# A routing probability that goes through a DRAM table instead of a second one-hot product

### What does this kernel compute?

```python
idx = jnp.argmax(probs, axis=-1)
prb = jnp.take_along_axis(probs, idx[:, None], axis=1)[:, 0]
one_hot = jax.nn.one_hot(idx, E, dtype=jnp.float32)
pos = (jnp.cumsum(one_hot, axis=0) * one_hot).sum(-1).astype(jnp.int32) - 1
kept = pos < C
buf = jnp.zeros((E, C, D), dtype=h.dtype).at[idx, pos_safe].set(x, mode='drop')
hmid = jax.nn.relu(jnp.einsum('ecd,edf->ecf', buf, w1) + b1[:, None, :])
ybuf = jnp.einsum('ecf,efd->ecd', hmid, w2) + b2[:, None, :]
y_tok = ybuf[idx, pos_g] * (prb * kept)[:, None]
```

### What was edited?

The second copy of `at_block` is gone, with the ScalarE operations that make it and half of the columns of the products in `psP`. Each step stores its 500 probabilities by token to a DRAM table `prob_rows` (one more transfer on SP, after the step's other ones). In the third stage GpSimd gathers, after the four token gathers of a group, four columns of probabilities with the same indices; ScalarE waits for them ahead of the scaling.

```diff
-            at_block = sb2("at_block", [T, J, 2, NB])
+            at_block = sb2("at_block", [T, J, NB])
...
+                    sp.wait_ge(s_place, NPLACE * (s + 1))
+                    passed(sp, s_sp_passed)
+                    sp.dma_start(prob_rows[bass.ds(s * TS, TS), :].rearrange("(p j) w -> p (j w)", j=J), prb[:, :])\
+                      .then_inc(s_prob_out, 16)
                     if ahead > 1 and isinstance(s, int) and s == NS - 3:
                         first_expert()
...
                 def hots(s, j):
...
-                    act.activation(at_block[:, j, 1, :], away[:, j, T3:T3 + NB], ACT.Relu, bias=prb[:, j:j + 1],
-                                   scale=nprb[:, j:j + 1]).then_inc(s_at_ready, 1)
...
-                    act.activation(nprb[:, :], prb[:, :], ACT.Copy, scale=-1.0).then_inc(s_away, 1)
...
+                    dve.wait_ge(s_prob_out, 16 * s)
                     nc.vector.reciprocal(prb[:, :], lsum[:, :]).then_inc(s_place, 1)
...
-                nc.vector.tensor_copy(prob[:, :], psP[0:T3, NB:2 * NB])
...
-                        ins = nc.tensor.matmul(psP[0:T3, 0:2 * NB], at_row[:, j, :],
-                                               at_block[:, j, :, :].rearrange("p n b -> p (n b)"),
+                        ins = nc.tensor.matmul(psP[0:T3, 0:NB], at_row[:, j, :], at_block[:, j, :],
...
+                    for j in range(J):
+                        pool.indirect_dma_start(out=prob[:, slot, j:j + 1], out_offset=None, in_=prob_rows,
+                                                in_offset=bass.IndirectOffsetOnAxis(ap=at[:, j:j + 1], axis=0),
+                                                bounds_check=N - 1, oob_is_err=False).then_inc(pr_in[slot], 16)
...
+                nc.gpsimd.memset(prob[:, :, :], 0.0).then_inc(s_prob0, 1)
+                pool.wait_ge(s_prob0, 1)
...
                     if pair == 0:
+                        act.wait_ge(pr_in[slot], 16 * J * used)
...
-                        ins = act.activation(ys[:, j, :], yb[:, j, :], ACT.Copy, scale=prob[:, bass.ds(J * (n - 1) + j, 1)])
+                        ins = act.activation(ys[:, j, :], yb[:, j, :], ACT.Copy, scale=prob[:, slot, j:j + 1])
```

More of the change, by code:

```diff
@@ L83, in gps_layer @@
     NB = E * ROWS // T3
+    prob_rows = nc.dram_tensor("prob_rows", [N, 1], F32, kind="Internal").ap()
     base = ExitStack()
@@ L135, in gps_layer @@
         base_b = sb("base_b", [1, J * E], BF16)
-        prob = sb("prob", [T3, NB])
         s_pool_passed = sem_in(base, "s_pool_passed")
@@ L673, in gps_layer @@
             prb = sb2("prb", [T, J])
-            nprb = sb2("nprb", [T, J])
             away = sb2("away", [T, J, T3 + NB])
             at_row = sb2("at_row", [T, J, T3])
-            at_block = sb2("at_block", [T, J, 2, NB])
+            at_block = sb2("at_block", [T, J, NB])
             listed_f = sb2("listed_f", [T3, NB])
@@ L729, in gps_layer @@
             s_place = sem_in(ph, "s_place")
+            s_prob_out = sem_in(ph, "s_prob_out")
+            s_sp_passed = sem_in(ph, "s_sp_passed")
             s_away = sem_in(ph, "s_away")
@@ L735, in gps_layer @@
             idx_in = [s_idx0, s_idx1]
-            NATT, NPR, NLG, NROUTE, NPLACE, NAWAY = 7, 3, 3, 11, 4, 9
+            NATT, NPR, NLG, NROUTE, NPLACE, NAWAY = 7, 3, 3, 11, 4, 8
             def over_steps(eng, step):
@@ L795, in _ @@
                     sp.wait_ge(x_out[par], 32 * (NS // 2 + (1 - par)))
+                sp.wait_ge(s_prob_out, 16 * NS)
             @block.gpsimd
@@ L841, in hots @@
                        .then_inc(s_at_ready, 1)
-                    act.activation(at_block[:, j, 0, :], away[:, j, T3:T3 + NB], ACT.Relu,
+                    act.activation(at_block[:, j, :], away[:, j, T3:T3 + NB], ACT.Relu,
                                    bias=tok_all[:, bass.ds(s * J + j, 1)], scale=ntok_all[:, bass.ds(s * J + j, 1)])\
                        .then_inc(s_at_ready, 1)
-                    act.activation(at_block[:, j, 1, :], away[:, j, T3:T3 + NB], ACT.Relu, bias=prb[:, j:j + 1],
-                                   scale=nprb[:, j:j + 1]).then_inc(s_at_ready, 1)
                 q_copy(0)
@@ L880, in one_hots @@
                     act.wait_ge(s_perm_mm, s)
-                    act.wait_ge(s_at_ready, 3 * J * s)
-                    act.activation(nprb[:, :], prb[:, :], ACT.Copy, scale=-1.0).then_inc(s_away, 1)
+                    act.wait_ge(s_at_ready, 2 * J * s)
                     passed(act, s_act_passed)
@@ L1058, in place @@
                     dve.wait_ge(s_route, NROUTE * s + 10)
-                    dve.wait_ge(s_at_ready, 3 * J * s)
+                    dve.wait_ge(s_at_ready, 2 * J * s)
                     nc.vector.tensor_scalar(blk[:, :], slotf[:, :], 1.0 / T3, 0.5 / T3 - 0.5, ALU.mult, ALU.add)\
@@ L1103, in _ @@
                 for j in range(J):
-                    for n, v in enumerate((tok_all[:, (NS - 1) * J + j:(NS - 1) * J + j + 1], prb[:, j:j + 1])):
-                        nc.vector.tensor_scalar(at_block[:, j, n, :], upto[:, T3:T3 + NB], blk[:, j:j + 1], v,
-                                                ALU.is_equal, ALU.mult).then_inc(s_at_ready, 1)
+                    nc.vector.tensor_scalar(at_block[:, j, :], upto[:, T3:T3 + NB], blk[:, j:j + 1],
+                                            tok_all[:, (NS - 1) * J + j:(NS - 1) * J + j + 1],
+                                            ALU.is_equal, ALU.mult).then_inc(s_at_ready, 1)
                 dve.wait_ge(s_perm_mm, NS)
                 nc.vector.tensor_tensor(listed_f[:, :], psP[0:T3, 0:NB], keep[:, :], ALU.mult).then_inc(s_perm_set, 1)
-                nc.vector.tensor_copy(prob[:, :], psP[0:T3, NB:2 * NB])
                 dve.wait_ge(s_perm_set, 1)
@@ L1216, in listed @@
                     for j in blocks:
-                        pe.wait_ge(s_at_ready, 3 * J * s + (3 * (j + 1) if j < J - 1 and not last else 3 * J))
-                        ins = nc.tensor.matmul(psP[0:T3, 0:2 * NB], at_row[:, j, :],
-                                               at_block[:, j, :, :].rearrange("p n b -> p (n b)"),
+                        pe.wait_ge(s_at_ready, 2 * J * s + (2 * (j + 1) if j < J - 1 and not last else 2 * J))
+                        ins = nc.tensor.matmul(psP[0:T3, 0:NB], at_row[:, j, :], at_block[:, j, :],
                                                start=isinstance(s, int) and s == 0 and j == 0, stop=last and j == J - 1)
@@ L1305, in gps_layer @@
             to_i = sb3("to_i", [T3, 2, J], I32)
+            prob = sb3("prob", [T3, ST, J])
             psX = [ps_in(ph, f"psX3{c}", [P, 512]) for c in range(KC)]
@@ L1319, in gps_layer @@
             s_xr_in3 = sem_in(ph, "s_xr_in3")
+            s_pr_in0 = sem_in(ph, "s_pr_in0")
+            s_pr_in1 = sem_in(ph, "s_pr_in1")
+            s_pr_in2 = sem_in(ph, "s_pr_in2")
+            s_pr_in3 = sem_in(ph, "s_pr_in3")
+            s_prob0 = sem_in(ph, "s_prob0")
             s_stats = sem_in(ph, "s_stats")
@@ L1348, in gps_layer @@
             xr_in, sc = [s_xr_in0, s_xr_in1, s_xr_in2, s_xr_in3], [s_sc0, s_sc1]
+            pr_in = [s_pr_in0, s_pr_in1, s_pr_in2, s_pr_in3]
             LAG = 3
@@ L1418, in scatter @@
                                                 bounds_check=N - 1, oob_is_err=False).then_inc(sc[par], 16)
+                nc.gpsimd.memset(prob[:, :, :], 0.0).then_inc(s_prob0, 1)
+                pool.wait_ge(s_prob0, 1)
+                passed(pool, s_pool_passed)
                 for g in range(ST):
@@ L1470, in _, with times_prob @@
                 act.wait_ge(s_b1_set, 1)
-                def times_prob(n, pair):
+                def times_prob(n, pair, slot, used):
                     if pair == 0:
+                        act.wait_ge(pr_in[slot], 16 * J * used)
                         act.wait_ge(s_yp_done, n - 1)
@@ L1502, in body @@
                             if f in (2, 3) and not is_first(e, st):
-                                times_prob(g, f - 2)
+                                times_prob(g, f - 2, (st - 1) % ST, e + 1 + (st - 1) // ST)
                             if f == 4 and not end:
@@ L1519, in _ @@
                 for pair in range(2):
-                    times_prob(NG, pair)
+                    times_prob(NG, pair, ST - 1, E)
             @block.vector
```

### What does the profiler show before the change?

The page is one execution under the profiler, slowest core; times in us unless marked ns, Lnnn a source line. Parts: engine busy times, 40 slices in busy tenths (PEclk is TensorE's granted clock), DMA queues, the critical chain, the costliest instruction groups (busy, mean ns, idle before and its releaser), DMA issues. The chain is left out here.

```text
span 1600.5 us, 30441 instructions
## 1 busy us (share of the span) xinstructions
PE 1447.2 (90%) x9008; PEld 1294.4 (81%) x9008; DVE 1128.2 (70%) x2907; ACT 895.8 (56%) x2016; POOL 683.6 (43%) x606
## 2 busy tenths in 40 slices
PE   5999999996887888888839999999999999999995
PEld 5999999995776666666728999999999999999994
DVE  5888888871776666666844776777777677776864
ACT  2555555551444554544536676767667676766662
POOL 1100000005565565556632456455645555465533
PEclk8999999995788788788869999999999999999998
DMA  3433333322343334333622121121313122121000
GB/s 81 84 83 83 83 83 83 83 58 71 83 107 93 86 95 104 86 95 102 158 59 64 31 75 25 29 75 48 96 39 93 35 76 55 42 78 43 15 14 18
DMA packets 131394, 112.47 MB, mean 70 GB/s; under 512 B 69328, under 2 KB 117137, under 8 KB 131196
## 3 DMA queue, kind: packets, MB, share of 16 engines
q1 hardware_dynamic: 78456, 72.83, 17.7%
q0 software_dynamic: 52864, 38.82, 10.7%
HBM read 76.17 MB, written 43.85 MB: 75 GB/s over the span
## 5 line engine op out<-in xcount | busy, mean ns | idle before, releaser
L1416 POOL DMA_INDIRECT out<-q_all,to_i x128 | 178.1, 1392 | 319.8 <-issue 285.1
L1618 DVE TENSOR_TENSOR h_lo<-q_all,h_hi 128x496 fp32r<-128x496 f32 x256 | 173.3, 677 | 198.4 <-PE psY L1679 81.4
L1494 ACT ACTIVATE h_hi<-psH,b_sb 128x496 fp32r<-128x496 f32 x256 | 172.7, 674 | 229.1 <-PE psH L1702 212.3
L1679 PE MATMUL psY<-w_hi,h_hi 128*124 128x256 f32 x1024 | 289.2, 282 | 0.0
L1679 PE MATMUL psY<-w_hi,h_lo 128*124 128x256 f32 x1024 | 287.1, 280 | 0.0
L1679 PE MATMUL psY<-w_lo,h_hi 128*124 128x256 f32 x1024 | 286.8, 280 | 0.0
L804 POOL DMA_INDIRECT gl<-alpha_l_table,idx x100 | 125.4, 1254 | 174.0 <-DVE pr L992 121.7
L1679 PEld LDWEIGHTS psY<-w_lo,h_hi 128*124 128x124 f32 x1024 | 188.9, 184 | 8.9
L1679 PEld LDWEIGHTS psY<-w_hi,h_hi 128*124 128x124 f32 x1024 | 188.8, 184 | 8.0
L1403 POOL DMA_INDIRECT q_all<-out,from_i x112 | 168.7, 1506 | 55.5 <-issue 55.5
L1679 PEld LDWEIGHTS psY<-w_hi,h_lo 128*124 128x124 f32 x1024 | 189.1, 185 | 0.0
(11 more groups left out here) (241 smaller groups left out, 3319.3 us busy)
## 6 DMA issues: line engine op xcount, KB each, us to landing
x_sb<-in_x SPq DMA_DIRECT2D x50, 448.0 KB
q_all<-in_L_ffn_w SPq DMA_DIRECT2D x16, 1024.0 KB
graph_table<-tab_sb SPq DMA_DIRECT2D x25, 511.0 KB
out<-xd SPq DMA_DIRECT2D x25, 448.0 KB
x_sb<-in_x SPq DMA_DIRECT2D x50, 52.0 KB
out<-q_all,to_i POOLq DMA_INDIRECT x128
q_all<-out,from_i POOLq DMA_INDIRECT x112
gl<-alpha_l_table,idx POOLq DMA_INDIRECT x100
```

The lines of the kernel that those rows point to most:

```text
L1416: pool.indirect_dma_start(out=out, in_=o_sb[:, par, j, :], in_offset=None, out_offset=bass.IndirectOffsetOnAxis(ap=to_i[:, par, j:j + 1], ...
L1494: act.activation(h_hi[:, f % 4, :], psH[f % 2][:, 0:TS3], ACT.Relu, bias=b1_sb[:, bass.ds(e * NF + f, 1)]).then_inc(s_hhi_ready, 1)
L1618: nc.vector.tensor_tensor(h_lo[:, f % 4, :], hf[:, f % 4, :], h_hi[:, f % 4, :].bitcast(F32), ALU.subtract).then_inc(s_hlo_ready, 1)
L1679: ins = nc.tensor.matmul(psY[par][j // 2][0:T3, (j % 2) * D:(j % 2 + 1) * D], hh[:, f % 4, j * T3:(j + 1) * T3], w[:, f, :], start=f == 0 ...
```

### How fast was the old version?

| | before |
|---|---|
| time, median of 3 (us) | 1595.37 (1593.51 to 1596.15) |
| profiled execution, its time / its span (us) | 1602.35 / 1600.5 |
| PE, DVE, ACT, POOL busy in the span | 90%, 70%, 56%, 43% |
| 540 to 640 us (second stage): PE, DVE, ACT, POOL busy (us of 100) | 81.91, 67.16, 49.39, 59.20 |
| the same, granted TensorE clock | 0.82 |
| 1000 to 1500 us (third stage): PE, ACT, POOL busy (us of 500) | 499.79, 345.95, 265.98 |
| `inv_t` of two steps in a row starts at (us) | 605.39 and 622.40 |
| first scatter of two groups in a row starts at (us) | 1007.23 and 1031.39 |
| first gather of the third stage starts at (us) | 825.75 |

### Faster or slower?

New time over old: 1.0187, so slower.

The change made the kernel slower: 1625.59 us (1618.57 to 1632.77) against 1595.69 us (1592.97 to 1599.76) in eight runs each, a ratio of 1.0187 with a 95% interval of 1.0163 to 1.0211.

| | before | after |
|---|---|---|
| span (us) | 1600.5 | 1623.2 |
| list of expert rows (`row_at`) written at (us) | 824.3 | 805.8 |
| from there to the end (us) | 776.2 | 817.4 |
| third stage, a group: from one group's first scatter to the next's (us, mean of the first 28 distances) | 23.01 | 24.79 |
| granted TensorE clock, 1400 to 1500 us | 1.00 | 0.97 |

The account below looks back on a forecast made before the run. TensorE was taken to bound both stages: its order the second, its products the third, with GpSimd's added work hidden. 11 + 1.5 - 0.3, about 12 us less, gave 1583 us, range 1573 to 1594 us.

Parts of the forecast that it names:

- the strongest way to a slower end: Third stage: small gathers cost 1.9 us or more, each of 28 groups grows about 0.7 us, total about 1603 us.
- the overlap: Third stage: GpSimd's twelve transfers a group take about 22 us, under the group's 24.2, so they stay hidden, if barely.
- The limit of 24.2 us: Third stage: length taken for a group, under which GpSimd's work of about 22 us had to stay.
- The four new issues: Third stage: four probability gathers a group, priced like the second stage's small gather, 4 x 1.55 us with gaps of 0.30.
- The removed work: Second stage: less TensorE and ScalarE work gives 9 to 13 us over 24 steps, plus some 1.5 from the last records.
- The products ahead of the transpose: Second stage: first six records of `listed` shrink from 1.46 to about 0.8 us, 0.5 to 0.6 us a step on the path.
- the last eight products: End of the second stage: the last eight records, with nothing to hide them, give some 1.5 us more.
- The ScalarE operations that are gone: Second stage: four of 0.48 us, one ahead of `inv_t`; gain 0.4 us a step if ScalarE ends TensorE's wait.
- The store of the probabilities: Second stage: the added store has a whole step to land; no cost counted.
- the later load of the first expert's weights: Start of the third stage: weights load some 5 us later but have slack; nothing counted.
- the memset: Ahead of the third stage's first gather: adds 0.3 us.

### Why was the prediction wrong?

The forecast was 1583 us, 12 us less; the kernel became 30 us slower, by the road that the forecast had named as the strongest way to a slower end and priced at 1603 us: GpSimd's work for a group of the third stage grows longer than the group.

**The main cause.** GpSimd, with twelve indirect transfers a group, became the bound of the third stage. A group (496 expert rows) takes 24.79 us in place of the 23.01 that TensorE needs, and the stage 41.2 us more. GpSimd's own time fills the group: 18.97 us in the twelve issues, 0.61 in its copies of indices, 5.22 between them; before the change it was 11.59, 0.79 and 10.64. With the gathers of probabilities left out from the fifth group on the kernel takes 1590.42 us beside 1600.16 for the kernel before, with two or three of the four 1591.08 and 1588.98, and with all four but indices beyond the table, so that nothing arrives, 1625.65. With all twelve transfers, and the same packets and bytes in the queue, but VectorE's finishing operations narrowed to a quarter, it takes 1586.4 us beside 1603.1 for the kernel before. So what costs is the time to issue the fourth transfer, over a threshold, and neither the traffic nor the wait for the probabilities.

**The step that failed** is the overlap: GpSimd's twelve transfers a group were to take "about 22, under the 24.2 us of a group. So it stays hidden". Both numbers were off.

- The limit of 24.2 us was the distance of one pair of scatters, 1007.23 and 1031.39. The mean of 28 groups is 23.01; every fourth group is longer. The spare time could have been read directly: before, between 900 and 1550 us, GpSimd idled 241.9 us ahead of 112 scatters, 8.6 us a group, of which 2.0 stay even when it is saturated (54.6 us for 27 groups after). 6.6 us were free. By this sum three more issues at 1.84 us (5.5) fit and four (7.4) don't, and the times turn there. With three the trace shows no spare time left, though, since issues are longer there too; the group is at 23.25 us.
- The cost. The four new issues were priced at 1.25 us each plus the gap of 0.30; they take 1.54, and the token gathers rose from 1.51 to 1.77. 0.29 us more for each of the four new ones and 0.26 for each of the four token gathers make 2.2 us a group, most of the way from 22 to 24.79. Part of it has nothing to do with neighbours: an unhindered gather of this stage takes 1.37 to 1.38 us (median of the first sixteen token gathers 1378 ns, in the trace before already), while the second stage's, which gave the price of 1.25, take 1.21 at the median. The rest comes with a meeting that did not exist before: GpSimd once stood still while VectorE made its copy and sum, and now issues through them. An issue that meets the wide sum takes 2.23 us against 1.47. Five issues of 3.35 to 5.30 us alone make some 16 of the 50 us that 28 groups lost (an estimate, against 1.6 us for the others). With these VectorE operations narrowed to a quarter and all twelve transfers kept, the mean issue fell from 1.59 to 1.44 us, the group to 22.99, and the kernel took 1586.4 us beside 1603.1.

The Trainium skill bears on this in "SBUF — State Buffer", section "SBUF: two separate sides": VectorE and GpSimd share one pair of SBUF ports, held exclusively for a whole instruction, and a VectorE instruction with two inputs in SBUF contends with a GpSimd instruction that reads SBUF. The sum has two such inputs, and the indices of an indirect transfer lie in SBUF, so the 2.23 us agree. The same page of the Trainium skill, under "Who interferes with whom", tells of a probe in which a `tensor_tensor` did not stall DMA and infers that descriptor generation needs the write interface that it leaves free; for these indirect transfers the measured lengths say otherwise, and they decide. The subtraction agrees far less: it too has two inputs in SBUF, and the sum's width, yet issues that met it took only 1.65 us. That narrowing VectorE's operations shortens the issues was shown; that the port and nothing else is the link was not.

The forecast's condition for the bad end, small gathers of 1.9 us or more, was not met (1.54), and it came all the same. Its price, 0.7 us a group, was too small for the same two reasons: 1.78 us for 28 groups is 50 us, of which 9 come back over the last groups, which gather nothing.

**The removed work, right in sum and wrong in place.** 12.5 us were forecast for the second stage, and the profiles show 13.5. That the sums agree is luck in the main, for the forecast had it as 0.5 to 0.6 us in each of 24 steps. The products ahead of the transpose did shrink from 1.46 to 0.82 us, as priced, yet a loop step (from one `inv_t` to the next, fifth to 22nd) went from 17.19 us (mean of two profiles) to 17.03 (mean of six), 0.16 us. The rest of the step absorbed it: from the start of the transpose to the start of `inv_t`, its copy on ScalarE, 3.4 us passed on the mean before and 3.7 after. What ends that wait is not settled; the profile calls it remote. About 8 us of the gain fell after the loop, between the 22nd `inv_t` and the list of expert rows, which ends the second stage (81.3 us before, 73.3 after on the mean). There the last eight products gave their share as forecast, 3.77 to 2.07 us, and TensorE's granted clock over that stretch was higher, 0.82 to 0.87 in the six profiles against 0.80 in both before: mixing of a step takes 3.81 us at the upper level, 2.4 GHz (granted 1.00), and 6.68 us where it runs mostly at the lower one, 1.2 GHz (granted 0.56). The ScalarE operations that are gone may have a part too: before, TensorE waited 5.5 us there for the `at_block` scaled with the probability. The parts were not separated.

**What held.** The store of the probabilities, the later load of the first expert's weights and the memset cost little. No engine is listed as waiting for the store, and the first gather starts 1.7 us behind the list in place of 1.5, near the 0.3 us counted for the memset. From the list to the end it is 2 us longer where the gathers are left out from the fifth group on (778.1 against 776.2). The probability gathers of the first four groups, which stand between the first token gathers there, may be the rest; that was not tried. Timed, that kernel gained 0.5%, 8 us.

### What carries over to other kernels?

An engine that is off the critical path has a budget, and it is the idle time ahead of the one instruction that waits for the others, divided by the turns, over many turns: here 6.6 us a group, and 0.15 us less a transfer took 1.8 us off each group. Count each indirect transfer as one issue whatever it moves, and price it from the stage where it will run, with the neighbours it will then run beside, not from a quieter one. Work that fills an engine's wait meets instructions that it never met before.

### What did the runs show of the hardware?

- An indirect gather of 124 rows takes GpSimd 1.37 us at the least, and 0.30 us pass to the next, for 1 KB a row, for 4 bytes a row, and for indices beyond the table (mean 1.57 us against 1.54 with data): the bytes don't enter. A scatter of 124 rows takes 1.32 us at the least, and the second stage's gathers of 125 rows 1.21.
- Indices beyond the table deliver nothing but save no traffic: GpSimd's queue has 56960 packets and 39.09 MB with them as with indices in the table, and 53376 packets where the 112 gathers are left out, 32 fewer for each.
- VectorE's wide operations on SBUF lengthen an issue that they meet, and not all alike: 2.23 us with the sum of 1024 columns (two inputs in SBUF), 1.65 with the subtraction of the same width (two inputs too), 1.58 with the predicated copy where the sum was not met as well, 1.38 with no VectorE work.
- TensorE's granted clock, 1.00 from 850 to 1500 us before, is lower where its work has gaps: 0.97 from 1400 to 1500 us after the change, where it was busy 92.93 us of 100; the statistics waited up to 6.3 us for tokens in that stage. With the VectorE operations narrowed it is 1.00 there again.
